# Graph network on one core: the x2 scale made for two groups at once, DVE clearing the gather buffers, and the last rows stored ahead of their scale

## The edit

There are four `O` buffers instead of two, and as many of the small columns. `scale3` runs once for two groups, on 8 values a partition instead of 4, in every second group. Stores go out in pairs. DVE clears two gather buffers at its start, and POOL no longer does; POOL's third gather comes after its first beta addition instead of before it. In the last two groups the 512 values of a row are stored when their sums are done (group 19 row by row, in four DMAs), and the four scale columns, 16 bytes a row, by two DMAs at the end.

```diff
-                for g in range(NG):
-                    if g:
-                        store(g - 1)
+                def last_store():
+                    g, b = NG - 1, (NG - 1) % RO
+                    sp.wait_ge(mean_ready, NG - 1)
+                    sp.dma_start(group_rows(x2, g - 1, F), O[:, b - 1, :, 0:F]).then_inc(last_rows, 16)
+                    for j in range(GROUP):
+                        sp.wait_ge(mean_ready, g + j + 1)
+                        sp.dma_start(group_rows(x2, g, F)[:, j:j + 1, :], O[:, b, j:j + 1, 0:F]).then_inc(last_rows, 16)
+                    sp.wait_ge(out_ready, NG // 2)
+                    for i in (g - 1, g):
+                        sp.dma_start(group_rows(x2, i, XW)[:, :, F:XW], O[:, i % RO, :, F:XW]).then_inc(last_rows, 16)
+                for g in range(NG - 1):
+                    if g % 2 and g >= 3:
+                        store(g - 3)
+                        store(g - 2)
                     if g + RX < NG:
                         sp.wait_ge(summed, g + 1)
                         load(g + RX)
-                store(NG - 1)
+                store(NG - 4)
+                store(NG - 3)
+                last_store()
...
                 gather(0)
-                for g in range(1, RG):
-                    pool.memset(G[g][:, :, :], 0.0).then_inc(init[g], 1)
-                    gather(g)
+                gather(1)
                 for g in range(NG):
                     pool.wait_ge(h_ready, GROUP * g + GROUP)
                     pool.sem_inc(go, 1)
                     pool.tensor_tensor(X[...], X[...], over(beta[...]), ALU.add).then_inc(res_ready, 1)
+                    if g == 0:
+                        gather(2)
                     if g + RG < NG:
                         gather(g + RG)
...
+                for b in range(1, RG):
+                    dve.memset(G[b][:, :, :], 0.0).then_inc(init[b], 1)
                 for g in range(NG):
                     stats2(g)
                     weigh(g)
-                    if g:
-                        scale3(g - 1)
+                    if g % 2 == 0 and g:
+                        scale3(g // 2 - 1)
                     add(g)
-                scale3(NG - 1)
+                scale3(NG // 2 - 1)
```

More of the change, by code:

```diff
@@ L1763, in layer1_nodes @@
     sem = core.sem
-    RX, RG = 4, 3
+    RX, RG, RO = 4, 3, 4
     init = [sem(f"n_init{b}") for b in range(RG)]
@@ L1771, in layer1_nodes @@
     o_squared, o_std, o_step, dis_ready, out_ready = (sem("no_" + n) for n in ("squared", "std", "step", "dis", "out"))
-    stored = [sem("n_st0"), sem("n_st1")]
+    stored = [sem(f"n_st{b}") for b in range(RO)]
+    last_rows = sem("n_lastrows")
     with ExitStack() as st:
@@ L1780, in layer1_nodes @@
         W = sb("W", [P, GROUP, F])
-        O = sb("O", [P, 2, GROUP, XW])
+        O = sb("O", [P, RO, GROUP, XW])
         square = sb("square", [P, 2, F])
         two = core.stats(st, "nz")
-        total, minus = sb("total", [P, 2, GROUP]), sb("minus", [P, 2, GROUP])
-        around, std3, inv3 = sb("around", [P, 2, GROUP]), sb("std3", [P, 2, GROUP]), sb("inv3", [P, 2, GROUP])
+        total, minus, around, std3, inv3 = (sb(n, [P, RO, GROUP]) for n in ("total", "minus", "around", "std3", "inv3"))
         gamma, beta = ahead["gamma"], ahead["beta"]
@@ L1801, in store @@
                 def store(g):
-                    sp.wait_ge(out_ready, g + 1)
-                    sp.dma_start(group_rows(x2, g, XW), O[:, g % 2, :, :]).then_inc(stored[g % 2], 16)
+                    sp.wait_ge(out_ready, g // 2 + 1)
+                    sp.dma_start(group_rows(x2, g, XW), O[:, g % RO, :, :]).then_inc(stored[g % RO], 16)
+                def last_store():
[8 more added lines that the diff above has]
+                        sp.dma_start(group_rows(x2, i, XW)[:, :, F:XW], O[:, i % RO, :, F:XW]).then_inc(last_rows, 16)
                 for b in range(RX):
                     sp.sem_inc(x_loaded[b], 16)
-                for g in range(NG):
-                    if g:
-                        store(g - 1)
+                for g in range(NG - 1):
+                    if g % 2 and g >= 3:
+                        store(g - 3)
+                        store(g - 2)
                     if g + RX < NG:
@@ L1812, in _ @@
                         load(g + RX)
-                store(NG - 1)
-                for b in range(2):
-                    sp.wait_ge(stored[b], 16 * (NG // 2))
+                store(NG - 4)
+                store(NG - 3)
+                last_store()
+                for b in range(RO):
+                    sp.wait_ge(stored[b], 16 * (NG // RO - b // 2))
+                sp.wait_ge(last_rows, 16 * (GROUP + 3))
             @block.gpsimd
@@ L1871, in around_mean @@
                             act.wait_ge(o_squared, GROUP * g + j - 1)
-                        act.activation(square[:, j % 2, :], O[:, g % 2, j, 0:F], ACT.Square, bias=minus[:, g % 2, j:j + 1],
-                                       accum_out=around[:, g % 2, j:j + 1]).then_inc(o_squared, 1)
+                        act.activation(square[:, j % 2, :], O[:, g % RO, j, 0:F], ACT.Square, bias=minus[:, g % RO, j:j + 1],
+                                       accum_out=around[:, g % RO, j:j + 1]).then_inc(o_squared, 1)
                         if j == 0:
-                            act.copy(O[:, g % 2, :, F:F + 2], over(dis(g), [P, GROUP, 2])).then_inc(dis_ready, 1)
+                            act.copy(O[:, g % RO, :, F:F + 2], over(dis(g), [P, GROUP, 2])).then_inc(dis_ready, 1)
                     act.wait_ge(o_squared, GROUP * g + GROUP)
-                    act.activation(std3[:, g % 2, :], around[:, g % 2, :], ACT.Sqrt, bias=keep["eps"][:, 0:1],
+                    act.activation(std3[:, g % RO, :], around[:, g % RO, :], ACT.Sqrt, bias=keep["eps"][:, 0:1],
                                    scale=1.0 / F).then_inc(o_std, 1)
@@ L1912, in add @@
                     dve.reciprocal(two["rstd"][:, n], two["std"][:, n]).then_inc(z_inv, 1)
-                    if g >= 2:
-                        dve.wait_ge(stored[g % 2], 16 * (g // 2))
+                    if g >= RO:
+                        dve.wait_ge(stored[g % RO], 16 * (g // RO))
                     dve.wait_ge(res_ready, g + 1)
@@ L1919, in add @@
                         i = GROUP * (g % 2) + j
-                        dve.scalar_tensor_tensor(out=O[:, g % 2, j, 0:F], in0=W[:, j, :], scalar=two["rstd"][:, i:i + 1],
+                        dve.scalar_tensor_tensor(out=O[:, g % RO, j, 0:F], in0=W[:, j, :], scalar=two["rstd"][:, i:i + 1],
                                                  in1=X[:, g % RX, j, 0:F], op0=ALU.mult, op1=ALU.add,
-                                                 accum_out=total[:, g % 2, j:j + 1]).then_inc(row_summed, 1)
+                                                 accum_out=total[:, g % RO, j:j + 1]).then_inc(row_summed, 1)
                         if g == NG - 1:
                             dve.wait_ge(row_summed, GROUP * g + j + 1)
-                            dve.tensor_scalar(minus[:, g % 2, j:j + 1], total[:, g % 2, j:j + 1], -1.0 / F, None,
+                            dve.tensor_scalar(minus[:, g % RO, j:j + 1], total[:, g % RO, j:j + 1], -1.0 / F, None,
                                               ALU.mult).then_inc(mean_ready, 1)
@@ L1929, in add, with scale3 @@
                         dve.sem_inc(summed, 1)
[L1930 to L1941, removed]
+                        dve.tensor_scalar(minus[:, g % RO, :], total[:, g % RO, :], -1.0 / F, None, ALU.mult).then_inc(mean_ready, 1)
+                def scale3(q):
+                    b = 2 * (q % 2)
+                    out = O[:, b:b + 2, :, :]
+                    dve.wait_ge(o_std, 2 * q + 2)
+                    dve.reciprocal(inv3[:, b:b + 2, :], std3[:, b:b + 2, :]).then_inc(o_step, 1)
+                    dve.wait_ge(o_step, 2 * q + 1)
+                    dve.tensor_tensor(out[:, :, :, F + 2:F + 3], inv3[:, b:b + 2, :].unsqueeze(3),
+                                      keep["dis"][:, 2 * GROUP * q:2 * GROUP * (q + 1)].rearrange("p (b j) -> p b j", b=2).unsqueeze(3),
+                                      ALU.mult).then_inc(o_step, 1)
+                    dve.wait_ge(o_step, 2 * q + 2)
+                    dve.wait_ge(dis_ready, 2 * q + 2)
+                    dve.tensor_tensor(out[:, :, :, F + 3:XW], minus[:, b:b + 2, :].unsqueeze(3), out[:, :, :, F + 2:F + 3],
                                       ALU.mult).then_inc(out_ready, 1)
+                for b in range(1, RG):
+                    dve.memset(G[b][:, :, :], 0.0).then_inc(init[b], 1)
                 for g in range(NG):
```

## The program it belongs to

```python
h = jnp.maximum(_layernorm(x, axis=-1), 0.0)
x = x + _L1_gnn_ref(h, ...)      # sums of messages per node + h, layer norm, * gamma + beta
h = jnp.maximum(_layernorm(x, axis=-1), 0.0)   # its scale is made here, and stored beside x
x = x + _L2_gnn_ref(h, edge_index, W, b)       # dis[row] * dis[col] * (h @ W.T + b), summed
```

## Baseline

| what | us |
|---|---|
| median of three runs | 2725.66 |
| the profiled execution, its own time | 2722.57 |
| its span in the profile | 2720.8 |
| DVE busy in 1927 to 2000 (73 us) | 69.11 |
| POOL busy in the same stretch | 64.40 |
| PE busy in the same stretch | 58.86 |
| store of one group of `O`, issue to landing, median (least to most) | 4.4 (3.9 to 6.1) |

### Profiler output for the unedited kernel

One profiled execution on the slowest core, in us unless ns is written; L12 is line 12 of the kernel. 1 busy time (PEld: TensorE's weight loads), 2 busy tenths in 40 slices (PEclk: granted clock), 3 DMA queues, 4 the chain that ended last, 5 costly groups with the idle time before them and its releaser, 6 DMA issues. The chain is left out here.

```text
span 2720.8 us, 39462 instructions
## 1 busy us (share of the span) xinstructions
PE 2367.6 (87%) x13379; PEld 2031.6 (75%) x13379; DVE 1534.7 (56%) x3087; ACT 1083.1 (40%) x1958; POOL 796.7 (29%) x683
## 2 busy tenths in 40 slices
PE   7889999999999899999999959966876449999465
PEld 7878898998888789999999948856332347777364
DVE  6733233232323566666666644468799567777554
ACT  2234334343433333333333336643686543332332
POOL 1001010100000111111111044434887445664566
PEclk9989999999999899999999979979899679999778
DMA  6101010100102333333332244333575765775444
GB/s 217 48 9 59 20 58 19 53 14 31 42 15 74 116 109 108 108 110 112 113 110 97 86 147 110 107 125 136 180 268 197 224 229 194 262 262 220 138 150 136
DMA packets 117374, 327.39 MB, mean 120 GB/s; under 512 B 24700, under 2 KB 38140, under 8 KB 99242
## 3 DMA queue, kind: packets, MB, share of 16 engines
q1 hardware_dynamic: 73666, 229.26, 23.2%
q0 software_dynamic: 42336, 97.19, 12.4%
q10 hardware_dynamic: 1296, 0.01, 0.0%
HBM read 244.82 MB, written 128.49 MB: 137 GB/s over the span
## 5 line engine op out<-in xcount | busy, mean ns | idle before, releaser
L137 PE MATMUL b_y_ps<-W23h,b_Rh 128*128 128x320 f32 x800 | 249.2, 312 | 0.0
L138 PE MATMUL b_y_ps<-W23l,b_Rh 128*128 128x320 f32 x800 | 246.1, 308 | 0.0
L139 PE MATMUL b_y_ps<-W23h,b_Rl 128*128 128x320 f32 x800 | 246.0, 308 | 0.0
L1055 POOL DMA_INDIRECT c_G<-T,c_idx x80 | 83.5, 1044 | 451.0 <-DVE c_U L1152 428.6
L137 PE MATMUL b_hid_ps<-b_hTh,W1h 128*128 128x512 f32 x500 | 200.0, 400 | 7.9 <-ACT b_Rh L668 7.9
L137 PE MATMUL c_u_ps<-W1h,c_hTh 128*128 128x320 f32 x640 | 201.2, 314 | 0.8 <-DVE c_U L1152 0.8
L139 PE MATMUL b_hid_ps<-b_hTh,W1l 128*128 128x512 f32 x500 | 198.7, 397 | 0.0
L138 PE MATMUL b_hid_ps<-b_hTl,W1h 128*128 128x512 f32 x500 | 198.7, 397 | 0.0
L138 PE MATMUL c_u_ps<-W1l,c_hTh 128*128 128x320 f32 x640 | 197.8, 309 | 0.0
L139 PE MATMUL c_u_ps<-W1h,c_hTl 128*128 128x320 f32 x640 | 197.7, 309 | 0.0
L766 DVE TENSOR_TENSOR b_Rl<-b_R,b_Rh 128x512 fp32r<-128x512 f32 x100 | 69.2, 692 | 224.0 <-ACT b_Rh L668 224.0
(11 more groups left out here) (418 smaller groups left out, 6933.4 us busy)
## 6 DMA issues: line engine op xcount, KB each, us to landing
b_X<-in_x SPq DMA_DIRECT2D x21, 1024.0 KB, 5.3
x<-n_O SPq DMA_DIRECT2D x20, 1032.0 KB, 4.4
g_X<-x SPq DMA_DIRECT2D x20, 1032.0 KB, 6.9
x<-c_XB SPq DMA_DIRECT2D x20, 1028.0 KB, 4.8
n_X<-x SPq DMA_DIRECT2D x20, 1028.0 KB, 5.9
x<-g_O SPq DMA_DIRECT2D x20, 1024.0 KB, 3.8
c_XB<-in_x SPq DMA_DIRECT2D x19, 1024.0 KB, 5.4
out<-g_B SPq DMA_DIRECT2D x19, 1024.0 KB, 4.8
```

What stands on the lines that cost most here:

```text
L137: pe.matmul(out, ah, bh, start=first, stop=False)
L138: pe.matmul(out, ah, bl, start=False, stop=False)
L139: return pe.matmul(out, al, bh, start=False, stop=last)
L1055: pool.indirect_dma_start(G[:, i // GROUP, i % GROUP, :], None, T0[:, :], bass.IndirectOffsetOnAxis(idx[:, i:i + 1], 0), bounds_check=ROWS ...
```

## Forecast, written ahead of the run

It took GpSimd's chain of gathers and beta additions to set the stage's pace; 4.8 us from the clears plus 1 us behind the hold gave 5.8 us, about 2719.8; it predicted 2719.5 us, 8 in 10 between 2712.5 and 2726.

## Measured

The edit hardly moved the run time (-0.16%).

The changed kernel takes 2720.48 us, the median of 11 runs (2717.05 to 2724.66), beside 2724.8 us for the kernel before, the median of 11 (2721.92 to 2727.92). The ratio is 0.9984, with a 95% interval from 0.9976 to 0.9992: 4.3 us faster, between 2.2 and 6.5.

What follows compares the result with a forecast made beforehand.

Steps and rivals of the forecast that it cites:

- The prediction's sum: Whole change: 4.8 us from the clears and 1 us in groups 17 to 19, 5.8 us, about 2719.8 us.
- its last line: Whole kernel: 2719.5 us; faster by over 0.2% at 0.55, within 0.2% at 0.39, slower at 0.06.
- GpSimd's chain sets the pace: In this stage, GpSimd's gathers and beta additions, 9.47 us a group, set when DVE gets to group 17.
- the gain of the clears: GpSimd's chain at the stage's start: two clears go, each 2.7 us less a 0.3 us gap, 4.8 us.
- DVE's 4.03 us of waiting before its first addition: DVE at the stage's start: this wait goes with the clears and is not added to their gain.
- The hold at group 17: DVE late in the stage: the 7.95 us stay, group 17's addition held instead; if not held, up to 8 us more.
- Halving the scale work: DVE, scale and shift for two groups: ten sets dropped, about half a us each; 1 us counted as gain.
- the 5 us: DVE's ten dropped sets of scale operations: most of this is lost, since DVE then waits for GpSimd's addition.
- The 1 us: DVE in groups 17 to 19, behind the hold: the only gain counted from the dropped scale work.
- the early store: Stage's end, 5.5 us after the last scale: late store shrinks to 16 KB in 1024 16-byte pieces; nothing counted.
- The slower way: DVE's clears hold back first gather some 4 us, 16-byte pieces take 6 us longer: 2730 us; slower: 0.06.

## Looking back

### Why the prediction was right in its sum and where its terms were not

**The main cause.** GpSimd no longer clears two gather buffers. With this part alone the stage got 5.3 us shorter and the whole time 0.9983 of the kernel before (0.9973 to 0.9992); the full change has 0.9984 (0.9976 to 0.9992). The prediction's sum was 5.8 us and its last line 2719.5 us; measured were 4.3 us (2.2 to 6.5) and 2720.48 us. It gave a chance of 0.55 to a gain of over 0.2% and 0.39 to less; the median gain is 0.16%, on the less likely side.

**GpSimd's chain sets the pace.** The waits in the kernel before don't tell which of the two engines it is, as neither waits for another for long (between 1927 and 2118 us of the span: us in all, times, longest; "issue" is no wait for another):

```profile
POOL n_G L1828 <- issue: 17.9, 66, 0.3
DVE n_O L1920 <- POOL n_X L1839: 4.0, 1, 4.0
...
POOL n_G L1828 <- PE n_z_ps L1963: 0.3, 2, 0.2
```

The runs tell it: work taken from GpSimd shortened the stage, and work taken from DVE came back as waits. The prediction put the gain of the clears at 4.8 us, twice the 2.7 us between a gather's end and the next one less a gap of 0.3 us. With the clears alone GpSimd's last beta addition ended 4.97 us earlier after the first gather. DVE's 4.03 us of waiting before its first addition was not gained on top, as predicted: the last scale operation, too, ended 4.97 us earlier.

**The hold at group 17 stays.** In the kernel before, a DVE operation on four values took 7.95 us while GpSimd did its last three beta additions back to back. The prediction was that, with the scale out of the way, group 17's addition would be held in its place. It was: 8.70 us in place of 0.75. When GpSimd's last two additions were made to wait for DVE, with all work kept, the longest addition of DVE was 0.79 us and the kernel took 0.9952 of the time before (0.9935 to 0.9968). The hold is also what ties the stage's end to GpSimd's chain: from the end of GpSimd's last addition to that of the last scale operation it took 24.69 us in all three profiles without paired scales and 23.55 to 23.57 in four with them, but 7.12 us once the hold was gone.

The Trainium skill has a rule for this in "SBUF — State Buffer", section "Who interferes with whom": a VectorE instruction with two inputs in SBUF contends with a GpSimd instruction that reads SBUF. The trace agrees: VectorE's operations with two SBUF inputs were held for 7.95 and 8.70 us, while the weighing, which has one input in PSUM, took 2.73 us for its four tiles beside GpSimd's additions (from 2083.93, in the changed kernel) and 2.72 beside its gathers (from 1924.36).

**Halving the scale work: the step that failed first.** The prediction, which gained 1 us here, said that most of the 5 us would be lost in waits for GpSimd, and that 1 us behind GpSimd's last addition would be left. The wait was right: with the pairing alone DVE's waits for beta additions rose from 4.0 us in one place to 8.6 in ten. The 1 us was right too: from GpSimd's last addition to the last scale operation 24.69 us went to 23.57 in kernels that differ in the pairing, both with the clears moved. But two costs were left out, and with the pairing alone the stage was 2.9 us longer, not 1 us shorter. The five profiles of kernels with paired scales show 151.95 to 152.83 us from the second beta addition to the eighteenth, the three of kernels without 151.26 to 151.34: GpSimd's own chain got 0.6 to 1.6 us longer. All of it lies in the issue of the 64 gathers between, 67.5 to 68.4 us with paired scales and 66.8 to 66.9 without; every issue there of over 1.06 us ran beside DVE's additions. And two groups' stores now wait for the last scale operation, so that with the pairing alone 8.05 us followed it instead of 5.49. The pairing alone took 1.0009 of the time before (1.0000 to 1.0019): it gains nothing and likely costs.

**The end of the stage: a mis-sized term.** The prediction counted nothing for the early store, because what is left at the end comes in pieces of 16 bytes. Those pieces landed 2.2 us after their issue, and the stretch behind the last scale operation went from 5.49 to 4.17 us (4.36 in a second profile). Stored as whole rows instead, the last two groups made it 7.73 us. So the early store is worth 3.6 us: 2.2 to 2.6 of them repay what the pairing cost there, the rest is gain. In the whole time this gain was not seen apart. The two misses, 3.9 us at the pairing and 3.6 us here, have opposite signs: that the sum came out near is luck in this part.

**The slower way did not come.** The prediction's way to a slower kernel was that DVE's clears hold back the first gather and that the pieces of 16 bytes take 6 us longer than the old store. The first gather's issues took 1.05, 1.01, 1.01 and 1.01 us beside the clears, as before, and the stretch that the pieces end got shorter.

**What stays open.** The stage gained 5.5 to 7.0 us over two profiles of each kernel, the whole time 4.3. Single profiles scatter by several us ahead of the stage, and whether the change has a part in that was not settled. Behind the stage the six profiles of kernels with a part of the change took 596.0 to 597.8 us, the two of the kernel before 594.7 and 592.9; the cause is not known. That DVE's additions lengthen the gathers more with paired scales because they then begin at another moment of the gather's issue is argued from the timelines and was not tried alone.

### What to carry to other kernels

When two engines run nose to tail and both look full, their busy time and waits may not tell which of them sets the pace; take work from each in turn. Here work taken from GpSimd shortened the stage by 5.3 us, and work taken from DVE came back as waits, 8.6 us in place of 4.0. An operation on four values that takes 7.95 us was here a hold by another engine; taking it away passed the hold on to the next operation with two inputs in SBUF, so look for what holds it instead (here a wait added on GpSimd, with no work removed, took 6.5 to 8.0 us from the stage, as much as the whole change or more). Batching at the end of a stage puts more bytes behind its last step (here 2.2 to 2.6 us), and that has to be paid back by storing early what is ready.

### What the runs showed of the hardware that had not been expected

DVE was held not by one GpSimd instruction but by the whole row of them. In the kernel before, its operation began at 2088.04 while GpSimd was in the second of three beta additions, of 4.14 us each (12.41 / 3), and ended at 2095.99, with the third (2095.95); the change from the second to the third, between which the profile shows no gap, did not let it in. The Trainium skill's "SBUF — State Buffer", section "Summary: rules for kernel authors", says that the second one to issue blocks until the first finishes; here it stayed blocked over a boundary, and the measurement decides.

The issue of a gather is lengthened too: it took 0.99 to 1.06 us as a rule and in some places 1.08 to 1.53 us, all of them beside DVE's additions, and these small sums are what GpSimd's chain lost to the pairing.

DMAs of 512 pieces of 16 bytes each (8 KB) landed after 2.2 us, about as soon as those of 256 KB in rows of 2 KB (2.1 us), and much sooner than the stores of 1032 KB when they went out in pairs (10.5 us, against 4.4 one at a time).
